# Expert loop of a transformer block: tiles described behind the scatter-addition, the plan folded into the stage before, and a planned count for the wait

### What is the reference?

```python
def _L0_ffn_ref(x, Wg, gamma, beta, W1, b1, W2, b2):
    xf = x.reshape(-1, orig_shape[-1])
    w, idx = jax.lax.top_k(xf @ Wg, 2)
    w = jax.nn.softmax(w, axis=-1)
    xhat = (xf - mu) * jax.lax.rsqrt(var + EPS)
    normed = xhat[None] * gamma[:, None, :] + beta[:, None, :]
    h = jax.nn.relu(jnp.einsum('end,edf->enf', normed, W1) + b1[:, None, :])
    out = jnp.einsum('enf,efd->end', h, W2) + b2[:, None, :] + xf[None]
    cw = jnp.sum(w[..., None] * jax.nn.one_hot(idx, E), axis=1)
    return jnp.einsum('ne,end->nd', cw, out).reshape(orig_shape)
...
h = _layernorm(x) * (1 + ca) + sa
x = x + ga * attention(h)
h = _layernorm(x) * (1 + cb) + sb
return x + gb * _L0_ffn_ref(h, ...)
```

### What does the change do?

`plan` goes as a stage of its own. Its arithmetic is put at the end of `after` on VectorE, its counting matmul at the end of TensorE's part there, and the padding rows are written by SyncE at a row number read into a register, in place of GpSimd's indirect DMAs. A row of waiting counts, `plan_w`, is made beside the plan. In `experts` GpSimd describes tiles 0 and 1 ahead of the loop, and then tile j + 2 behind the addition of tile j. An addition waits for the landing of the addition two tiles back, and for the count of `plan_w` on the other buffer's semaphore: this is the addition just ahead where the expert changes, and otherwise the one three tiles back. Names have four buffers, and the additions a semaphore for each of two buffers.

```diff
+                sp.dma_start(rows_d[E * REGION:E * REGION + P, :], pad[:, :]).then_inc(null_out, DMA)
+                sp.wait_ge(pad_done, 1)
+                for e in range(E):
+                    row = sp.value_load(padu[0:1, e:e + 1], min_val=0, max_val=(E - 1) * REGION + N)
+                    sp.dma_start(rows_d[ds(row, P), :], pad[:, :]).then_inc(padded, DMA)
+                sp.wait_ge(null_out, DMA)
+                sp.wait_ge(padded, E * DMA)
...
+                pe.wait_ge(counted, 1)
+                pe.matmul(p_r[:, 0:E], ones_bf[:, :], counts[:, :], start=True, stop=True).then_inc(n_done, 1)
...
-                    links.inc(dve.tensor_tensor(counts[:, :], counts[:, :], msum[:, :], ALU.add))
+                    if g < GROUPS - 1:
+                        links.inc(dve.tensor_tensor(counts[:, :], counts[:, :], msum[:, :], ALU.add))
+                    else:
+                        dve.tensor_tensor(counts[:, :], counts[:, :], msum[:, :], ALU.add).then_inc(counted, 1)
...
-def plan(nc, sb, ps, sem, rows_d, ones_bf, counts, pad, base_e, part, iota_t, steps, tri8, plan_e, plan_r):
...
-            @block.tensor
-            def _(pe):
-                pe.matmul(p_n[:, 0:E], ones_bf[:, :], counts[:, :], start=True, stop=True).then_inc(n_done, 1)
-
-            @block.gpsimd
-            def _(pool):
-                pool.wait_ge(pad_done, 1)
-                for e in range(E):
-                    pool.indirect_dma_start(rows_d[:, :], bass.IndirectOffsetOnAxis(ap=padu[:, e:e + 1], axis=0),
-                                            pad[:, :], None).then_inc(padded, DMA)
-                pool.wait_ge(padded, DMA * E)
-
...
                 dve.wait_ge(n_done, 1)
-                link(dve.tensor_copy(cnt[:, :], p_n[:, 0:E]))
+                link(dve.tensor_copy(cnt[:, :], p_r[:, 0:E]))
                 link(dve.tensor_tensor(pads[:, :], cnt[:, :], base_e, ALU.add))
-                dve.tensor_scalar(padu[:, :], pads[:, :], part, None, ALU.add).then_inc(pad_done, 1)
+                dve.tensor_copy(padu[:, :], pads[:, :]).then_inc(pad_done, 1)
 
...
+                link(dve.tensor_tensor(past[:, 1:ET], ex[:, 1:ET], ex[:, 0:ET - 1], ALU.is_gt))
+                link(dve.scalar_tensor_tensor(out=plan_w[:, 1:ET], in0=past[:, 1:ET], scalar=float(DMA), in1=ahead[:, 0:ET - 1],
+                                              op0=ALU.mult, op1=ALU.add))
...
-        y_out = sem("e_y_out")
+        y_out = [sem(f"e_y_out{k}") for k in range(2)]
...
-                def describe(j, k):
-
-                    pool.wait_ge(x_in[k], DMA * (half(j, k) + 1))
-                    need(pool, y_out, DMA * (j - 1))
-                    pool.tensor_copy(name[:, k, :], xg[:, k, C:C + 2].bitcast(I32)).then_inc(name_done, 1)
+                def describe(j):
+
+                    k = j % 2
+                    pool.wait_ge(x_in[k], DMA * (j // 2 + 1))
+                    need(pool, y_done, j - 1)
+                    pool.tensor_copy(name[:, j % 4, :], xg[:, k, C:C + 2].bitcast(I32)).then_inc(name_done, 1)
                     pool.tensor_copy(gate[:, k, :], xg[:, k, C + 2:C + 3]).then_inc(gate_done, 1)
                     pool.wait_ge(name_done, j + 1)
                     pool.indirect_dma_start(gain[:, k, :], None, gain_d[:, :],
-                                            bass.IndirectOffsetOnAxis(ap=name[:, k, 1:2].bitcast(U32), axis=0)).then_inc(gain_in[k], DMA)
-
-                def add_rows(j, k):
+                                            bass.IndirectOffsetOnAxis(ap=name[:, j % 4, 1:2].bitcast(U32), axis=0)).then_inc(gain_in[k], DMA)
+
+                def add_rows(j):
+
+                    k = j % 2
+                    need(pool, y_out[k], DMA * (j // 2))
+                    if 0 < j < 3:
+                        pool.wait_ge(y_out[1 - k], DMA)
+                    elif j >= 3:
+                        landed = pool.value_load(plan_w[0:1, j:j + 1], min_val=DMA, max_val=DMA * ET)
+                        pool.wait_ge(y_out[1 - k], landed)
+                        pool.tensor_tensor(spot_p[:, j % 8:j % 8 + 1], mhalf[:, 0:1], mhalf[:, 0:1], ALU.mult)
                     pool.wait_ge(y_done, j + 1)
-                    need(pool, y_out, DMA * j)
-                    pool.indirect_dma_start(outf[:, :], bass.IndirectOffsetOnAxis(ap=name[:, k, 0:1].bitcast(U32), axis=0),
+                    pool.indirect_dma_start(outf[:, :], bass.IndirectOffsetOnAxis(ap=name[:, j % 4, 0:1].bitcast(U32), axis=0),
                                             yo[:, k, :], None, bounds_check=N - 1, oob_is_err=False,
-                                            compute_op=ALU.add).then_inc(y_out, DMA)
-
-                describe(0, 0)
-
-                def body(j, k):
-                    describe(j, k)
-                    add_rows(j - 1, 1 - k)
-                for j in range(1, ET):
-                    body(j, j % 2)
-                add_rows(ET - 1, 0)
-                pool.wait_ge(y_out, DMA * ET)
+                                            compute_op=ALU.add).then_inc(y_out[k], DMA)
+
+                describe(0)
+                describe(1)
+                for j in range(ET):
+                    add_rows(j)
+                    if j + 2 < ET:
+                        describe(j + 2)
+                for k in range(2):
+                    pool.wait_ge(y_out[k], DMA * ((ET + 1 - k) // 2))
...
-                    need(dve, y_out, DMA * (j - 1))
+                    need(dve, y_out[k], DMA * half(j, k))
```

More of the change, by code:

```diff
@@ L142, in block_kernel @@
         idb = sb("idb", [P, TILES, 2], I32)
+        ahead = sb("ahead", [P, ET + 1], I32)
+        plan_w = sb("plan_w", [P, ET], I32)
         pad = sb("pad", [P, PW])
@@ L173, in block_kernel @@
                 after(nc, sb, ps, sem, xf, outf, y_d, wo, wg, w2, w_all, w_in, rows_d, ident, mhalf,
-                      before_me, ones_bf, iota_e, base_e, mod_d, mod_bc, counts, idb, pad)
-            plan(nc, sb, ps, sem, rows_d, ones_bf, counts, pad, base_e, part, iota_t, steps, tri8, plan_e, plan_r)
+                      before_me, ones_bf, iota_e, base_e, mod_d, mod_bc, counts, idb, pad, iota_t, steps, tri8, plan_e, plan_r, ahead, plan_w)
             experts(nc, sb, ps, sem, w1, w_all, w_in, rows_d, gain_d, outf, b2, ident, bias1, norm_g, norm_b,
-                    plan_e, plan_r)
+                    plan_e, plan_r, plan_w, mhalf)
 def opening(nc, sb, ps, sem, v):
@@ L300, in _ @@
                 pool.iota(ints[:, 17 + ET:17 + ET + 32], pattern=[[P, 32]], base=0, channel_multiplier=0).then_inc(s_const, 1)
+                pool.iota(v["ahead"][:, :], pattern=[[DMA, (ET + 1) // 2], [0, 2]], base=0, channel_multiplier=0).then_inc(s_const, 1)
                 pool.iota(v["idb"][:, :, 0], pattern=[[P, TILES]], base=0, channel_multiplier=1).then_inc(s_const, 1)
@@ L475, in finish_rows @@
                     dve.tensor_scalar(g, g, 1.0, None, ALU.add).then_inc(s_rowsdone, 1)
-                    dve.wait_ge(s_const, 18)
+                    dve.wait_ge(s_const, 19)
                     dve.tensor_copy(v["flts"][:, :], v["ints"][:, :]).then_inc(s_link, 1)
@@ L889, in after @@
 def after(nc, sb, ps, sem, xf, outf, y_d, wo, wg, w2, w_all, w_in, rows_d, ident, mhalf,
-          before_me, ones_bf, iota_e, base_e, mod_d, mod_bc, counts, idb, pad):
+          before_me, ones_bf, iota_e, base_e, mod_d, mod_bc, counts, idb, pad, iota_t, steps, tri8, plan_e, plan_r, ahead, plan_w):
     with ExitStack() as mem:
@@ L924, in after @@
         posu = sb("c_posu", [P, 2, G * TOP], U32, ctx=mem)
+        cnt = sb("c_cnt", [P, E], ctx=mem)
+        pads = sb("c_pads", [P, E], ctx=mem)
+        padu = sb("c_padu", [P, E], U32, ctx=mem)
+        more = sb("c_more", [P, E, 32], ctx=mem)
+        tl = sb("c_tiles", [P, E], ctx=mem)
+        sel = sb("c_sel", [P, E, E], ctx=mem)
+        ends = sb("c_end", [P, E], ctx=mem)
+        first = sb("c_first", [P, E], ctx=mem)
+        lim = sb("c_lim", [P, 2], ctx=mem)
+        jc = sb("c_jc", [P, ET], ctx=mem)
+        ge = sb("c_ge", [P, ET, E - 1], ctx=mem)
+        gs2 = sb("c_gs2", [P, ET, E - 1], ctx=mem)
+        ex = sb("c_ex", [P, ET], ctx=mem)
+        se = sb("c_se", [P, ET], ctx=mem)
+        rl = sb("c_rl", [P, ET], ctx=mem)
+        rw = sb("c_rw", [P, ET], ctx=mem)
+        past = sb("c_past", [P, ET], ctx=mem)
+        far = sb("c_far", [P, ET], ctx=mem)
         p_o = [ps(f"c_po{k}", G * C, mem) for k in range(2)]
@@ L956, in after @@
         sent = [sem(f"c_sent{i}") for i in range(2)]
+        counted = sem("c_counted")
+        n_done = sem("c_n_done")
+        pad_done = sem("c_pad_done")
+        null_out = sem("c_null_out")
+        padded = sem("c_padded")
         ALL = TOP * G * DMA
@@ L1298, in _ @@
                 link(dve.tensor_tensor(sel[:, :, :], tri8[:, :, :], over(tl[:, :], 1, E), ALU.mult))
[L1299 to L1303, removed]
+                link(dve.reduce_sum(ends[:, :], sel[:, :, :], AX_X))
```

(21 more changed lines are left out.)

### Where does the old version spend its time?

How to read it: one execution, slowest core, us unless ns; L and a number is a source line. 1 busy time by engine, 2 the same in 40 slices (tenths; PEclk the granted TensorE clock), 3 DMA queues, 4 the chain that set the end, 5 groups by cost and what they waited for, 6 DMA issues and landing times. The chain is left out here.

```text
span 2087.5 us, 46346 instructions
## 1 busy us (share of the span) xinstructions
PE 1850.1 (89%) x13484; PEld 1486.5 (71%) x13485; DVE 1100.0 (53%) x3467; ACT 832.7 (40%) x2023; POOL 431.4 (21%) x492
## 2 busy tenths in 40 slices
PE   7979999999999999999999599717888888888887
PEld 3447777777777777777778488616777777777776
DVE  5536666666666676666766358842323233322222
ACT  2346666666666666666666312311111111111110
POOL 1000011010010101101011117662333323323333
PEclk9989999999999999999999799958999999999999
DMA  4675665756657566575665357845656566655564
GB/s 164 253 183 122 154 157 136 169 138 155 154 139 168 134 159 152 141 165 135 162 148 143 100 174 227 287 139 179 161 144 156 151 157 163 157 149 145 157 152 104
DMA packets 239685, 330.56 MB, mean 158 GB/s; under 512 B 24256, under 2 KB 158252, under 8 KB 239504
## 3 DMA queue, kind: packets, MB, share of 16 engines
q1 hardware_dynamic: 212160, 277.96, 49.3%
q0 software_dynamic: 21696, 44.04, 9.3%
q10 hardware_dynamic: 5776, 7.93, 1.1%
HBM read 173.05 MB, written 57.03 MB: 110 GB/s over the span
## 5 line engine op out<-in xcount | busy, mean ns | idle before, releaser
L822 DVE CUSTOM_DVE_ANT_0 a_s<-a_ps,causal 128x640 f32<-128x640 f32 (+7 forms) x512 | 385.5, 753 | 304.0 <-issue 238.0
L776 ACT ACTIVATE a_p<-a_s,a_nmax 128x640 f32<-128x640 f32 (+7 forms) x512 | 398.7, 779 | 58.8 <-DVE a_nmax L822 51.4
L1436 PE MATMUL e_ph<-e_xT,e_w 128*128 128x128 f32 x2272 | 284.3, 286 | 82.1 <-DMA e_w<-in_L_ffn_W_dram 49.5
L701 PE MATMUL a_ps<-a_ka,a_q 128*128 128x512 f32 (+2 forms) x768 | 352.4, 459 | 0.0
L1436 PEld LDWEIGHTS e_ph<-e_xT,e_w 128*128 128x128 f32 x2272 | 273.8, 200 | 106.3 <-issue 103.6
L716 PE MATMUL a_pt<-ident,a_p 128*128 128x128 f32 x2304 | 336.4, 273 | 0.1
L1476 ACT ACTIVATE e_hT<-e_ph,channels 128x128 f32<-128x128 f32 x284 | 81.0, 368 | 613.0 <-PE e_ph L1436 613.0
L730 PE MATMUL a_py<-a_pT,a_v 128*64 128x128 f32 x4608 | 308.1, 278 | 0.9 <-issue 0.9
L789 ACT COPY a_pT<-a_pt 128x512 f32<-128x512 f32 (+3 forms) x448 | 191.3, 457 | 256.8 <-PE a_pt L716 256.8
L716 PEld LDWEIGHTS a_pt<-ident,a_p 128*128 128x128 f32 x2304 | 272.3, 140 | 27.4 <-issue 0.6
L1447 PE MATMUL e_po<-w_all,e_hT 128*128 x1136 | 262.7, 384 | 18.1 <-issue 16.9
(11 more groups left out here) (158 smaller groups left out, 1609.0 us busy)
## 6 DMA issues: line engine op xcount, KB each, us to landing
e_w<-in_L_ffn_W_dram SPq DMA_DIRECT2D x71, 1024.0 KB, 7.4
values<-b_v SPq DMA_DIRECT2D x32, 512.0 KB, 2.9
a_v<-values SPq DMA_DIRECT2D x32, 512.0 KB, 4.2
a_q<-a_high SPq DMA_DIRECT2D x128, 128.0 KB, 3.3
a_q<-a_low SPq DMA_DIRECT2D x128, 128.0 KB, 3.3
a_ka<-a_high SPq DMA_DIRECT2D x128, 128.0 KB, 2.9
a_ka<-a_low SPq DMA_DIRECT2D x128, 128.0 KB, 2.7
a_kb<-a_high SPq DMA_DIRECT2D x128, 128.0 KB, 2.5
```

Source lines behind the costliest of these rows:

```text
L701: mm = pe.matmul(p_s[h][:, at:at + w], q_s[k][:, h, i * P:(i + 1) * P], keys[:, h, at:at + w], start=(part == 0), stop=(part == 1))
L776: act.activation(prob[:, u % 4, 0:w], scor[:, u % 2, 0:w], ACT.Exp, scale=-1.0, bias=nmax[:, k, u:u + 1], accum_out=rsum[:, k, u:u + 1]).t ...
L822: dve.tensor_tensor_reduce(out=scor[:, h, 0:w], in0=p_s[h][:, 0:w], in1=causal[:, T - w:T], scale=-SCALE, scalar=3e38, op0=ALU.add, op1=AL ...
L1436: mm = pe.matmul(p_h[k][:, f * P:(f + 1) * P], w1_t[:, k, c, f * P:(f + 1) * P], xT[:, c, :], start=(c == 0), stop=(c == KC - 1))
```

### What were the times without the change?

| | before |
|---|---|
| median of three runs | 2080.61 us |
| the profiled execution's own time | 2089.13 us |
| its span in the trace | 2087.5 us |
| TensorE matmul busy | 1850.1 us (89%) |
| VectorE busy | 1100.0 us (53%) |
| ScalarE busy | 832.7 us (40%) |
| GpSimd busy | 431.4 us (21%) |
| chain that ended last: share of scatter-additions in flight | 22% |

### Faster or slower?

Faster: a run takes 7.0% less time than it did.

The changed kernel takes 1938.36 us (median of four runs, 1936.5 to 1939.76), against 2083.76 us for the kernel before (median of four runs, the three from before and one more beside the changed kernel). The ratio is 0.9302 with a 95% interval of 0.9273 to 0.9331.

The account below looks back on a forecast made before the run. It took the loop to be bound by a ring through the addition's landing, afterwards by TensorE; 77 to 94 us there plus about 13 us at the hand-over, 90 to 107 us off 2080.6, gave 1982 us, range 1965 to 2005.

Parts of the forecast that it names:

- hand-over: Between the plan's matmul and the loop's first load: nearly all of 13.8 us goes, about 13 us.
- The ring that bounds the loop: Loop before: description, addition's issue and its landing hold the next description; 9.48 us in one tile, 9.17 us per tile.
- TensorE as the next bound: Loop after the change: TensorE bounds it at 7.75 to 8.0 us per tile; 77 to 94 us over about 66 tiles.
- The additions' waits: Loop: an addition's 7.2 us landing fits into two tiles, and at an expert's change is still under one tile.
- GpSimd's own work: Loop: about 3.6 us plus the new register load and a small multiplication also fits in a tile.
- The danger that was named: Loop: two additions sharing queues with 1 MB loads stretch landing to over 19 us; about 2100 us, chance slower 0.02.

### Why the direction was right and the size was not

**Main cause.** In the kernel before, GpSimd could describe the next tile only when an addition had landed, and the next loads of rows and weights waited for that description. The change takes this one wait away. With it put back alone in the changed kernel, the loop takes 9.21 us a tile (9.17 before the change, 7.23 after) and the kernel 2077.32 us: the loop's gain of 136 us is gone, and only the hand-over's remains. With the wait away TensorE sets the pace: eight more transposes, 0.87 us of TensorE's time, make a tile 0.82 us longer.

**The ring that bounds the loop.** The prediction said that a tile's description, the addition issued behind it and that addition's landing follow each other in a ring, and that this ring, not TensorE, set the 9.17 us a tile. It read this from the timeline of one tile, and it was right.

**TensorE as the next bound.** Right in kind, wrong in size, and this is the step that failed. The prediction said that TensorE sets the pace once the ring is gone, and put that pace at 7.75 to 8.0 us a tile; it is 7.23 us. That TensorE sets it shows on the page of the changed kernel as well, where the chain that ended last is TensorE's work for 27% of the span and next to nothing else (in the kernel before, additions in flight were 22% of the span):

```profile
PE 27%; DMA 0%; issue 0%; SPq 0%; POOL 0%; DVE 0%; DVEq 0%; POOLq 0%
```

The pace was read off a tile in which TensorE had just stood idle. In that tile the second product begins 4.28 us after the first (1838.62 to 1842.90), where a running loop shows 3.79 us (1704.93 to 1708.72); and from the start of the second product to the start of the next first one, a running loop needs 3.46 us (1708.72 to 1712.18), where the prediction counted its whole modelled duration of 3.72 us. Together 0.49 + 0.26 = 0.75 us a tile. It allowed for 0.25 us of this at most.

The right number stood in the kernel before. Its first four tiles run ahead of the ring, since the two descriptions that their loads hang on wait for no landing. TensorE's timeline there:

```profile
1436.27 3.73 PE L1436 MATMUL e_ph<-e_xT,e_w 128*128 128x128 f32 x32
...
1440.06 3.62 PE L1447 MATMUL e_po<-w_all,e_hT 128*128 x16
1443.51 3.73 PE L1436 MATMUL e_ph<-e_xT,e_w 128*128 128x128 f32 x32
```

The distance of the two first products is 7.24 us, with no idle time between. 70 tiles x (9.17 - 7.24) is 135 us, and with 13 us for the hand-over 148 us: the measured change, within 3 us of the medians. The prediction also counted 66 tiles where 70 gain; that is 4 x 1.94 = 8 us.

TensorE's busy share misleads here too. The stretches below (us, busy time and number of instructions of TensorE's products, its weight loads, VectorE, ScalarE, GpSimd; then granted clock, DMA share, GB/s) are of the kernel before and of the kernel after:

```profile
1500.00:2060.00 560.00, 471.69 (x2996) 417.38 (x2995) 165.82 (x480) 67.71 (x238) 174.24 (x240) 0.98 0.60 153
```

```profile
1450.00:1930.00 480.00, 476.79 (x3272) 447.92 (x3270) 181.52 (x525) 74.32 (x260) 206.94 (x327) 1.00 0.75 192
```

Products are 84% busy before (471.69 of 560 us), which leaves 16% to gain; in fact a tile lost 21% (7.23 against 9.17 us). The granted clock, 0.98 of full speed before and 1.00 after, can account for at most about 2 of these 21 points. The weight loads go from 75% (417.38 of 560) to 93% (447.92 of 480), and 75/93 is 0.80, near the 0.79 of the tile's time. The Trainium skill, "Perfetto Trace Analysis", section "Identifying the Most-Contended Engine", says that the busy share of matmuls is a poor measure of how near TensorE is to its peak, as pipelined matmuls look smaller in a trace, and names the weight loads' busy share as one of two better measures. These two stretches agree on the better measure, 0.80 against 0.85 by the products (84/99), though here a tile's products look longer in the stalled loop, 7.7 us (84% of 9.17) against 7.2 us (99% of 7.23).

**The additions' waits.** The prediction said that an addition's wait, for the one two back or at a change of expert for the one just ahead, fits into the changed loop at the landing of 7.2 us. The waits do cost nothing, but at a change of expert this is luck: 7.2 us would have filled a tile of 7.23 us. The landing itself fell to 4.5 us. With every addition made to wait for the one just ahead, and no planned count, the kernel took 1937.54 us against 1938.36 us with the count. The planned count by expert gives nothing measurable. GpSimd's own work fits, as was said: GpSimd is idle 3.7 to 3.9 us in each tile looked at.

**The danger that was named,** two additions in flight that share queues with the weight loads and stretch each other's landing to over 19 us, did not arise: additions landed within 5.2 us and were issued 7.23 us apart, and the traces show the additions in GpSimd's queue and the loads in SyncE's. The landing got shorter. In the tiles looked at, an addition is issued 0.87 us behind a weight load before the change, and 4.5 us behind one after it, with that load half over; behind the gain fetch ahead of it in its queue it is issued 1.3 us before and 5.0 us after. The price of about 2100 us for this danger also left out the 13 us of the hand-over; with them it is nearer to 2090 us.

**The hand-over.** The prediction said that nearly all of the 13.8 us between the plan's matmul and the loop's first load goes, about 13 us. The loop's first DMA comes 12.7 us earlier, and with the description's wait put back, which leaves only this part of the gain, the kernel is 15.9 us faster than the kernel before (ratio 0.9915, 0.9883 to 0.9947). Right.

### What carries over to other kernels?

When a ring is removed, read the pace of the engine that takes over from tiles in which it runs without a stall, start to start, such as the first tiles before the ring closes; a stalled tile holds starting gaps that go away with the stall. Before paying for finer waits, compare the landing with the pace of the loop: a transfer that is over before the next one is ready can be waited for at no cost. A landing time belongs to its place in the loop: look at which large load the same event releases ahead of it, and at what stands just ahead of it in its own queue.

### What did the hardware show that was not expected?

The landing of one and the same scatter-addition, 128 rows of 1 KB, depends on the 1 MB weight load beside it. It takes 7.2 us when issued 0.87 us behind the load (1840.27 and 1841.14), 4.5 us when issued 4.5 us behind it (1702.62 and 1707.09; the next load follows 2.8 us later), 3.9 us when issued 5.4 us behind it (in the changed kernel with eight more transposes a tile), and 3.8 us with a load of 256 KB in the kernel before.

The DMA packets in the traces show where the time goes (medians over the full tiles between 1500 and 1920 us). After the change, and with the small load in the kernel before, an addition's first packet starts 2.2 us after its issue. In the kernel before it starts after 4.2 us, just as the gain fetch ahead of it in GpSimd's queue ends, and that fetch takes 5.7 us to its last packet where it takes 3.8 us beside the small load. The addition's packets then take 2.7 us in the kernel before, 1.9 us after the change and 1.3 us beside the small load. Of the 2.7 us by which the change shortened the landing, about 2.0 us are thus the earlier start, no longer behind the fetch, and the rest faster packets. The Trainium skill, "DMA: Bandwidth & Descriptors", section "Issuing engines are not separate DMA queues", says that transfers started by different engines end up on the same 16 DMA engines and interleave there; the traces agree in that a load issued by SyncE lengthens an addition issued by GpSimd by up to 3.4 us (7.2 against 3.8), its wait behind the fetch included.

The ring of before was thus partly of its own making: with the waits unchanged and only the weight load cut to a quarter (the other three quarters are left out), the kernel took 1950.43 us in one run and 7.20 us a tile, TensorE's pace.
